# Normalising the next row block one step earlier in a two-layer sandwich kernel

## The diff under test

For every block but the first, the variance chain of the layer-A output on VectorE moves from the head of block `i + 1` to the end of block `i`, and the matching pair on ScalarE moves from behind `tp_evac(i)` to ahead of it. The computation and the number of operations stay as they are.

```diff
@@ scalar engine
                 for i in range(NT if on(p, PH_APOST) else 0):
-                    sc.wait_ge(c_vA, v_pi(p, i))
-                    rstd_chain(i, "rA", c_rA)
+                    if i == 0:
+                        sc.wait_ge(c_vA, v_pi(p, 0))
+                        rstd_chain(0, "rA", c_rA)
                     sc.wait_ge(c_pst, v_pi(p, i))
                     sc.activation(x2out[i % 2][:], strans[i % 2][:, 0:D],
                                   AF.Square,
...
                     sc.wait_ge(c_v1, v_pi(p, i))
                     rstd_chain(i, "r1", c_r1)
+                    if i + 1 < NT:
+                        sc.wait_ge(c_vA, v_pi(p, i + 1))
+                        rstd_chain(i + 1, "rA", c_rA)
                     if on(p, PH_BH) and (i < NT - 1 or NT - 1 < NBANK):
                         tp_evac(i)
@@ vector engine
-                for i in range(NT if on(p, PH_APOST) else 0):
+                def reds_varA(i):
                     v.wait_ge(c_ev, v_ev(p, 0, NSLAB - 1, NT - 1))
...
                     var_chain("asum", "qsum", "muA", i).then_inc(c_vA, 1)
+
+                for i in range(NT if on(p, PH_APOST) else 0):
+                    if i == 0:
+                        reds_varA(0)
                     v.wait_ge(c_rA, v_pi(p, i))
                     wstr_grp(v, p, 0, i)
                     wseq(v, s_x0r, e_pi(p, i))
...
                                     ALU.subtract, ALU.mult).then_inc(c_xm, 1)
+                    if i + 1 < NT:
+                        reds_varA(i + 1)
```

## What the kernel has to compute

```python
x = L0_attn_data                                       # 16384 x 4096, f32
# layer A: weight masked in 32 x 32 blocks
x = x + _layernorm(_layernorm(x) @ (weight * elem_mask).T)
# layer B: base weight plus LoRA experts, top 2 of 28 by a gate
z = _layernorm(x)
logits = z @ gate_W.T
top_vals, top_idx = jax.lax.top_k(logits, 2)           # softmax over the two
h = einsum('nd,erd->ner', z, lora_A) * (gate_full * 2.0)[:, :, None]
x = x + _layernorm(z @ base_W.T + einsum('ner,eor->no', h, lora_B))
```

## The kernel as it stood

| what | value |
| --- | --- |
| time, median of two runs | 3044.7 us (3020.71 and 3068.7) |
| profiled execution, its own time | 3026.75 us |
| its span on the slowest core, core 1 | 3024.8 us |
| spans of the eight cores | 2992.8 to 3024.8 us |
| busy share of TensorE, VectorE, ScalarE, core 1 | 69%, 24%, 22% |
| granted TensorE clock, core 1, whole span | 0.852 |
| the touched stage of pass 1, from 700 to 950 us: TensorE, VectorE, ScalarE busy | 107.29, 90.46, 73.46 us of 250 |
| the touched stage of pass 2, from 2150 to 2385 us | 93.08, 91.81, 72.51 us of 235 |
| the layer-B product of pass 2, from 2385 to 2750 us, TensorE busy | 335.78 us of 365 |

### Its profile

How to read it: one execution, slowest core, us unless ns; L and a number is a source line. 1 busy time by engine, 2 the same in 40 slices (tenths; PEclk the granted TensorE clock), 3 DMA queues, 4 the chain that set the end, 5 groups by cost and what they waited for, 6 DMA issues and landing times.

```text
span 3024.8 us, 44811 instructions; the slowest of 8 cores (2992.8 to 3024.8 us)
## 1 busy us (share of the span) xinstructions
PE 2091.6 (69%) x18432; PEld 1801.0 (60%) x18432; DVE 723.0 (24%) x772; ACT 661.3 (22%) x2401; POOL 88.9 (3%) x168
## 2 busy tenths in 40 slices
PE   0367898884356899999202799999444599999910
PEld 0256777774234788888201588888333488888810
DVE  5634544550443000000245300000044300000033
ACT  1221112111333222222002322222133322222200
POOL 0000000000000000000000000000000000000000
PEclk9789999997666999999656899999756799999965
DMA  9989999985553443534789522221455443443468
GB/s 188 208 196 194 195 180 190 198 194 141 161 153 117 96 98 77 107 74 109 240 274 288 157 105 76 100 104 72 113 167 167 106 98 86 86 99 77 133 213 294
DMA packets 180776, 448.55 MB, mean 148 GB/s; under 512 B 77888, under 2 KB 147520, under 8 KB 155744
## 3 DMA queue, kind: packets, MB, share of 16 engines
q0 software_dynamic: 23392, 243.28, 36.6%
q1 hardware_dynamic: 157184, 202.40, 22.2%
HBM read 436.14 MB, written 117.44 MB: 183 GB/s over the span
## 4 chain that ended last, share of the span: by engine, by line
PE 47%; DMA 26%; DVE 12%; issue 5%; SPq 5%; ACT 3%; DVEq 0%; ACTq 0%; POOLq 0%; POOL 0%
PE pb L562 28%; PE pb L476 16%; DMA flex<-mk 13%; DMA strans<-stg 6%; DMA restile<-x 5%; SPq L331 3%; DVE strans L865 2%; DVE bms L717 2%; PE pb L566 2%; SPq L345 2%; DVE x2out L861 1%; DMA stg<-strans 1%; DVE x2out L902 1%; DVE stats L755 1%; ACT xfm L631 1%
## 5 line engine op out<-in xcount | busy, mean ns | idle before, releaser
L476 PE MATMUL pb<-wsl,xfm 128*128 128x256 bf16 x8192 | 955.5, 281 | 348.5 <-DMA xfm<-strans 304.7
L476 PEld LDWEIGHTS pb<-wsl,xfm 128*128 128x128 bf16 x8192 | 823.0, 101 | 477.0 <-issue 359.7
L562 PE MATMUL pb<-wsl,xfm 128*128 128x256 bf16 x7680 | 881.4, 273 | 32.4 <-ACT dump L621 32.4
L562 PEld LDWEIGHTS pb<-wsl,xfm 128*128 128x128 bf16 x7680 | 751.2, 98 | 128.6 <-issue 40.3
L601 ACT ACTIVATE strans<-pb 128x256 bf16<-128x256 f32 x256 | 98.9, 386 | 785.1 <-PE pb L476 765.8
L617 ACT ACTIVATE strans<-pb 128x256 bf16<-128x256 f32 x256 | 98.7, 385 | 748.6 <-PE pb L566 730.3
L886 DVE TENSOR_REDUCE stats<-stats 128x1 f32<-128x16 f32 x16 | 2.6, 162 | 955.8 <-ACT dump L621 955.8
L535 PE MATMUL pbM<-ident,strans 128*128 128x128 bf16 x256 | 37.5, 301 | 279.5 <-DVE strans L878 262.0
L535 PEld LDWEIGHTS pbM<-ident,strans 128*128 128x128 bf16 x256 | 22.3, 127 | 295.3 <-issue 295.3
L738 DVE TENSOR_TENSOR wsl<-wsl,pexp_all 128x8192 bf16<-128x8192 bf16 x16 | 139.1, 8692 | 175.1 <-DMA wsl<-wt 174.8
L717 DVE TENSOR_REDUCE bms<-flex 128x128 bf16<-128x4096 bf16 x32 | 141.2, 4418 | 68.9 <-DMA flex<-mk 68.9
(11 more groups left out here) (72 smaller groups left out, 1026.6 us busy)
## 6 DMA issues: line engine op xcount, KB each, us to landing
restile<-x SPq DMA_DIRECT2D x32, 2048.0 KB, 11.2
wsl<-bw POOLq DMA_DIRECT2D x32, 2048.0 KB, 14.7
flex<-mk POOLq DMA_DIRECT2D x32, 1024.0 KB, 29.4
wsl<-wt POOLq DMA_DIRECT2D x16, 2048.0 KB, 20.9
wscr<-wsl SPq DMA_DIRECT2D x16, 2048.0 KB, 31.1
stg<-strans SPq DMA_DIRECT2D x64, 512.0 KB, 14.3
strans<-stg SPq DMA_DIRECT2D x128, 256.0 KB, 6.9
wsl<-wscr POOLq DMA_DIRECT2D x16, 2048.0 KB, 9.5
```

The costliest lines, as they stand in the source:

```text
L476: ins_ = t.matmul(pb(i)[:, 0:NW], lhsT(k, i), wsl[w % 2][:, k * NW:(k + 1) * NW], start=(k == 0), stop=(k == KC - 1))
L562: t.matmul(pb(i)[:, 0:NW], lhsT(k, i), wsl[w % 2][:, k * NW:(k + 1) * NW], start=(k == 0), stop=False)
```

## Forecast, written ahead of the run

It took the wait for ScalarE's pair behind eight copies as the bound, the load of x as second limit. About 4 us (pass 1) plus 30 (pass 2), less some 5, off 3026 gave 2996 us, range 2966 to 3032.

## Measured

Change in run time: -1.8%.

Over the comparable runs the changed kernel took 0.9822 of the time before, with an interval of 0.9794 to 0.9849; the medians of all runs are 2976.96 us after and 3025.36 us before. Executions in which a die showed a lower clock are left out of the ratio and stand in the medians. By the ratio about 54 us went (0.0178 x 3025). The profiled execution took 2962.2 us.

A forecast was written before the change was run, and what follows sets the result against it.

The forecast's parts named there:

- About 5.1 us a block from the pair: Touched stage, VectorE's wait before its first normalisation: starting about 1.2 us after the variance removes about 5.1 us per wait.
- Pass 2, some 30 us: Touched stage, pass 2: load landing after 10.3 us allows a block every 21.0 us, gaining about 6 x 5.1 us.
- Pass 1, about 4 us: Touched stage, pass 1: load landing after 15.0 us allows a block every 25.7 us, gaining about 6 x 0.7 us.
- 5 us off for loads that land later in denser transfers: Loads of x, both passes: denser transfers land later, so some 5 us is taken off the gain.
- The way to the other side: Later loads bound every block as before; ScalarE's 0.8 us copy delay adds to 14 blocks: 11 us more, 3037 us.
- What follows just starts earlier: Work behind the touched stage in each pass: bound by TensorE, it only starts earlier; no size given.

## Afterwards

### Why the prediction was right in direction and short by some 25 us

The forecast was 2996 us against a profiled 3026 us, a gain of about 30 us, made up of 4 us in pass 1 and 30 us in pass 2, less 5 us for loads that land later. About 54 us went.

The main cause of the measured outcome is the place of ScalarE's pair. Before, the pair of small operations that the next block's first normalisation needs stood in ScalarE's list behind eight copies that wait for TensorE's transposes one by one, and VectorE was idle for 6.34 us a block although the variance was ready. With the pair in the middle of the copies the idle time was 3.5 us and the kernel took 0.9879 of the time before; with the pair ahead of them the idle time was 1.1 us where no load was late, and the kernel took 0.9822 of the time before. With the pair left behind the copies and the loads of x issued a block earlier, the time was 0.9999 of before, so the load was not what held the blocks back. The Trainium skill says in "PSUM — Partial Sum Buffer", section "Engine vs sequencer instructions", that the queues of ScalarE and VectorE are strictly first in, first out. The trace agrees: the variance stood ready at 802.84 us, and the pair began at 808.20 us, behind the eighth copy. Core 1 of the kernel before, the eighth copy and the pair:

```profile
807.71 0.59 ACT L631 ACTIVATE xfm<-pb 128x512 bf16<-128x512 f32 x1
808.20 0.29 ACT L578 ACTIVATE stats<-stats,consts 128x1 f32<-128x1 f32 x1
...
808.58 0.29 ACT L582 ACTIVATE stats<-stats,consts 128x1 f32<-128x1 f32 x1
```

Point by point:

- **About 5.1 us a block from the pair: right, less what the load takes back.** VectorE's idle time ahead of the normalisation fell from 6.34 us to 1.1 to 2.5 us in most steps, and a block now comes every 21.0 to 22.8 us once the first load is past, other than on cores with late loads.
- **Pass 2, some 30 us: right.** Averaged over the cores, the seven steps from a pass's first normalisation to that of its eighth block went from 182.0 to 152.1 us, by 29.9 us; 28.7 us of it came in the six steps that had waited for ScalarE.
- **Pass 1, about 4 us: wrong, and this is the step that failed.** It took the load of x as the limit of a block there: "with 15.0 us in pass 1 every 25.7 us, only 0.7 us less than now". The seven steps went from 182.3 to 155.2 us on the mean of the cores, by 27.1 us. Two things were taken wrongly. First, 15.0 us to landing was the highest of all cores, that of core 1, which was profiled because it was the slowest; over the eight loads of the pass the medians of the other cores were 10.4 to 14.0 us. Core 2 of the same execution, VectorE's waits from 700 to 900 us:

```profile
DVE x2out L861 <- DMA restile<-x: 43.6, 2, 34.9
DVE x2out L861 <- ACT stats L582: 31.8, 5, 6.4
```

  Of seven waits two ended with a load, those of the entry and the first step, and all others with ScalarE; its loads landed after 10.4 us. Second, a landing time was treated as a fixed price. Core 1 in the changed kernel landed its loads after 12.9 us at the median of pass 1, with 10.0 us for the fastest, and its steps fell from 24.99 to 21.47 us within the stage before the last rose to 23.85; even there the seven steps went from 184.3 to 164.4 us, by 20 us.
- **5 us off for loads that land later in denser transfers: about the right size, the cause not shown.** With the loads issued a block earlier on top of the change, the six steps that this edit touches took 2.6 us less in pass 1 and 2.5 us less in pass 2 than in the changed kernel run beside it. In pass 2 the median landing rose from 9.8 or 9.9 us to 10.4 to 10.9 us on five cores and stayed at 10.3 us on core 1; in pass 1 it fell on six of the eight.
- **The way to the other side, 0.8 us of delay for the copies in every block: the delay is there, but mostly off the path.** The first copy came 1.26 us after the transposes had begun (792.99 to 794.25), where it had been 0.69 us. On core 5 the gate product of that block still ended at 805.45 us, ahead of the square's end at 806.15 us, so nothing waited for it. In some blocks the product does end last: in the first seven blocks of a pass ScalarE waited for it in up to three blocks, by up to 1.5 us in all, depending on the core, and before the change in none.
- **What follows just starts earlier: right.** The two touched stages gave 57.0 us by the traces and the time fell by about 54 us.

What made core 1's loads of pass 1 land late, before and less so after, stays open: the runs changed when loads are issued, and nothing else that bears on a load.

### What to carry to other kernels

Where an engine's list holds a long chore that waits step by step for another engine (here eight copies behind eight groups of transposes), put the small operations that free the next block ahead of it, if their inputs are ready by then; look at the engine that executes the list: here the lines moved on VectorE's side left that engine's list as it was, and only ScalarE's order changed. Before a load is taken as the next limit, read its landing time and the waits on all cores, not on the slowest alone. And expect the second limit close behind: an early load gained nothing before the reorder, and only some 5 us by the traces after it, too little to stand out in the times.

### What the runs showed of the hardware

The same load of 2048 KB, in the same stage and from the same line of the kernel before, landed after 9.6 us at the fastest and 15.8 us at the latest. The medians of the cores differ, and in pass 1 before they are alike by neighbours: 14.0 and 14.9 us on cores 0 and 1, 10.4 and 10.4 on 2 and 3, 13.5 and 12.6 on 4 and 5, 11.0 and 12.0 on 6 and 7. When the load came every 22 us instead of every 26 us, its median fell on six cores in pass 1 and rose on five in pass 2, by 0.5 to 1.1 us. The Trainium skill says in "HBM Reference", section "Specifications (TRN2)", that the two cores of a pair share the bandwidth of their HBM; no run here separates that from other reasons for the late loads.

The gate product, 32 matmuls of one shape, took from 4.88 to 6.50 us in the eight blocks of pass 1 on core 0 of the run with the pair ahead and the loads early. That goes with the clock granted to TensorE, from 0.73 of the full 2.4 GHz over the shortest to 0.54 over the longest: time times clock is 3.5 to 3.6 us in all eight. Over the first 3.5 us of the longest (829.54 to 833.00) the granted clock was 0.50, the lower level of 1.2 GHz, as it had been in the 7.5 us before, in which TensorE had only short groups of transposes and was busy for 4.2 us. The length matters only once the product ends last.
